# Layer 3's attention on TensorE: fp32 products replaced by fp32r products of high and low parts

## The edit

The score and the mix run in fp32r. The operands are split into a high part, which is the value rounded to fp32r, and a low part, which is the rest. A head has only 64 rows, so both parts of q stand on the two halves of the array's 128 rows, against the high part of k on both halves, and then against its low part: two matmuls accumulate the whole product. For the mix the high and low parts of v stand beside each other in 128 columns, and the high and low probabilities come one after the other; a fold matrix adds the halves when the result is turned back. ScalarE writes high parts, VectorE low ones, and DMAs copy parts of q and k to the other half. The score uses one pair of PSUM banks, the transposes two pairs in turn, and the mix comes six steps behind, ahead of the transposes. The reciprocals of the sums are worked out once for all tiles. The first round's Wq and Wk are loaded during layer 2's second matmul, the others as soon as their places come free.

```diff
-HALVES_B = ((0, 512), (512, N - 512))
+HALVES_P = ((0, 512), (512, NP - 512))
...
+        q_s = [place(f"q_{p}", [P, KD, N], FR, arena_at + n * KW) for n, p in enumerate(("even", "odd"))]
+        mixed_t = [place(f"mixed_{p}", [P, KD, N], F32, arena_at + n * KW) for n, p in enumerate(("even", "odd"))]
+        k_hi2 = [place(f"k_hi_{p}", [P, KD * N + 1], FR, arena_at + (2 + n) * KW) for n, p in enumerate(("even", "odd"))]
+        k_lo2 = [place(f"k_lo_{p}", [P, KD * N + 1], FR, arena_at + (4 + n) * KW) for n, p in enumerate(("even", "odd"))]
+        val = place("val", [T, NT, HEADS, P], FR, arena_at + 6 * KW)
+        turned_at_ = [arena_at + 6 * KW + NT * HEADS * P, annex_at + 2 * KD * D + PW]
+        turned_lo_at = [annex_at + 2 * KD * D, annex_at + 2 * KD * D + 2 * PW]
+        p_hi = [place(f"p_hi_{p}", [T, NT * N + 1], FR, turned_at_[n]) for n, p in enumerate(("even", "odd"))]
+        p_lo = [place(f"p_lo_{p}", [T, NT * N + 1], FR, turned_lo_at[n]) for n, p in enumerate(("even", "odd"))]
+        q_lo = place("q_lo", [P, KD, N], FR, turned_at_[1])
+        v_tmp = place("v_tmp", [T, NT, D], F32, turned_lo_at[1])
...
+            def load(to, name, l, sem_):
+                sp.dma_start(to, p3[name][l]).then_inc(sem_, 16)
...
+            sp.wait_ge(z_psum, 4 * KD)
+            load(w_qk[0], "Wq", 0, qk_in)
+            load(w_qk[1], "Wk", 0, qk_in)
+            sp.wait_ge(z_psum, 6 * KD)
+            load(w_vs[0], "Wv", 0, vs_in)
+            load(w_vs[1], "Ws", 0, vs_in)
+            load_biases(0)
...
+            for l in range(LAYERS):
+                uses = l * 4 * KD
+                sp.wait_ge(qk_lo, uses + 2 * KD)
+                for half, tile in ((0, q_s[0]), (1, q_s[1])):
+                    sp.dma_start(tile[(1 - half) * HD:(2 - half) * HD, :, :].bitcast(F32),
+                                 q_lo[half * HD:(half + 1) * HD, :, :].bitcast(F32)).then_inc(copies_in, 16)
+                sp.wait_ge(qk_lo, uses + 4 * KD)
+                for half in range(2):
+                    for tile in (k_hi2[half], k_lo2[half]):
+                        sp.dma_start(tile[(1 - half) * HD:(2 - half) * HD, 0:KD * N].bitcast(F32),
+                                     tile[half * HD:(half + 1) * HD, 0:KD * N].bitcast(F32)).then_inc(copies_in, 16)
+                if l + 1 < LAYERS:
+                    load(w_qk[0], "Wq", l + 1, qk_in)
+                    load(w_qk[1], "Wk", l + 1, qk_in)
+                    sp.wait_ge(vs_out, (l + 1) * 2 * NT)
+                    load_biases(l + 1)
+                    sp.wait_ge(mixed_part, l * STEPS + STEPS - NT)
+                    load(w_vs[0], "Wv", l + 1, vs_in)
+                    load(w_vs[1], "Ws", l + 1, vs_in)
+                else:
+                    sp.dma_start(mlp1, p3["W1"]).then_inc(mlp_in, 16)
+                    sp.wait_ge(score_psum, LAYERS * STEPS + 2)
+                    sp.dma_start(mlp2, p3["W2"]).then_inc(mlp_in, 16)
...
+                pe.wait_ge(copies_in, l * 96 + 96)
...
                 def score(n):
 
                     h, t = divmod(n, NT)
-                    pe.wait_ge(score_out, through(l * STEPS + n - 2))
-                    for at, m in HALVES_B:
-                        mm = t_.matmul(PS[0:T, n % 2 * 2 + at // 512, 0:m], q_t[h % 2][:, h // 2, t * T:(t + 1) * T],
-                                       k_t[:, h // 2, at:at + m], start=True, stop=True)
+                    pe.wait_ge(score_out, through(l * STEPS + n - 1))
+                    for part in (k_hi2, k_lo2):
+                        for at, m in HALVES_P:
+                            mm = t_.matmul(PS[0:T, at // 512, 0:m], q_s[h % 2][:, h // 2, t * T:(t + 1) * T],
+                                           part[h % 2][:, h // 2 * N + at:h // 2 * N + at + m],
+                                           start=(part is k_hi2), stop=(part is k_lo2))
                     mm.then_inc(score_psum, 1)
 
                 def turn(n):
 
                     pe.wait_ge(probs_out, through(l * STEPS + n))
-                    pe.wait_ge(turn_out, through(l * STEPS + n - 1))
+                    pe.wait_ge(turned_lo, through(l * STEPS + n - 2))
                     for st in range(NT):
-                        mm = t_.transpose(PS[0:T, 4 + st // 4, st % 4 * P:st % 4 * P + T],
+                        mm = t_.transpose(PS[0:T, 2 + n % 2 * 2 + st // 4, st % 4 * P:st % 4 * P + T],
                                           probs[:, n % 2, st * T:(st + 1) * T], identT)
                     mm.then_inc(turn_psum, 1)
...
                     if st == 0:
-                        pe.wait_ge(turn_out, through(l * STEPS + n + NT - 1))
-                        if h % 2 == 0 and h > 0:
-                            pe.wait_ge(pair_out, l * KD + h // 2)
-                    for at, m in HALVES_B:
-                        mm = t_.matmul(PS[:, 6 + at // 512, 0:m], val[:, st, h * P:(h + 1) * P],
-                                       probs_t[:, h % 2, st * N + at:st * N + at + m],
-                                       start=(h % 2 == 0 and st == 0), stop=(h % 2 == 1 and st == NT - 1))
+                        pe.wait_ge(val_lo, l * NT + NT)
+                        pe.wait_ge(turned_lo, through(l * STEPS + n + NT - 1))
+                        if h > 0:
+                            pe.wait_ge(mixed_out, l * HEADS + h)
+                    for part in (p_hi, p_lo):
+                        for at, m in HALVES_P:
+                            mm = t_.matmul(PS[:, 6 + at // 512, 0:m], val[:, st, h, :],
+                                           part[h % 2][:, st * N + at:st * N + at + m],
+                                           start=(st == 0 and part is p_hi), stop=(st == NT - 1 and part is p_lo))
                     mm.then_inc(mixed_part, 1)
 
                 score(0)
                 for n in range(STEPS):
                     if n + 1 < STEPS:
                         score(n + 1)
+                    if n >= MIX_LAG:
+                        mix(n - MIX_LAG)
                     turn(n)
-                    if n >= NT:
-                        mix(n - NT)
-                for n in range(STEPS - NT, STEPS):
+                for n in range(STEPS - MIX_LAG, STEPS):
                     mix(n)
                 pe.wait_ge(score_out, through(l * STEPS + STEPS - 1))
-                pe.wait_ge(pair_out, (l + 1) * KD)
+                pe.wait_ge(mixed_out, (l + 1) * HEADS)
+                pe.wait_ge(fold_ready, 1)
                 for t in range(NT):
-                    for j in range(KD):
-                        mm = t_.transpose(PS[0:T, t, j * P:(j + 1) * P], mixed_t[:, j, t * T:(t + 1) * T], ident[:, :])
+                    for h in range(HEADS):
+                        mm = t_.matmul(PS[0:T, t, h * HD:(h + 1) * HD], mixed_t[h % 2][:, h // 2, t * T:(t + 1) * T], fold,
+                                       start=True, stop=True)
                     mm.then_inc(heads_psum, 1)
...
+                for tiles, bias in ((q_s, bq_c), (k_hi2, bk_c)):
                     for m in range(KD):
                         for at, n in HALVES:
-                            act.wait_ge(proj, l * (4 * KD + 2 * NT) + use + 1)
-                            nc.scalar.activation(to[0:n_p, m, at:at + n], PS[0:n_p, use % 8, 0:n], ACT.Identity,
-                                                 bias=bias[0:n_p, m:m + 1]).then_inc(qk_out, 1)
+                            act.wait_ge(proj, l * PROJ + use + 1)
+                            for half in range(2):
+                                rows = slice(half * HD, (half + 1) * HD)
+                                to = tiles[half][rows, m, at:at + n] if tiles is q_s else (
+                                    tiles[half][rows, m * N + at:m * N + at + n])
+                                ins = nc.scalar.activation(to, PS[rows, use % 8, 0:n], ACT.Identity,
+                                                           bias=bias[rows, m:m + 1])
+                            ins.then_inc(qk_hi, 1)
                             use += 1
+                for t in range(NT):
+                    act.wait_ge(vs_out, l * 2 * NT + t + 1)
+                    nc.scalar.copy(val[:, t, :, 0:HD], by_head(v_tmp[:, t, :])).then_inc(val_hi, 1)
...
-                def keep_turned(n):
+                def keep_hi(n):
                     act.wait_ge(turn_psum, through(l * STEPS + n))
                     h, t = divmod(n, NT)
                     if t == 0 and h >= 2:
                         act.wait_ge(mixed_part, l * STEPS + n - NT)
-                    nc.scalar.copy(probs_t[:, h % 2, :].rearrange("p (s n) -> p s n", n=N)[:, :, t * T:(t + 1) * T],
-                                   two_banks(4, T, NT * P).rearrange("p (t n) -> p t n", n=P)[:, :, 0:T]
-                                   ).then_inc(turn_out, 1)
-
-                def keep_pair(j):
-
-                    act.wait_ge(mixed_part, l * STEPS + (j + 1) * 2 * NT)
-                    for at, m in HALVES_B:
```

(160 more changed lines are left out.)

97 lines of the change are left out of this document (35 added, 62 removed).

## What the kernel has to compute

```python
for l in range(2):
    q = (x @ Wq[l] + bq[l]).reshape(N, H, D)
    k = (x @ Wk[l] + bk[l]).reshape(N, H, D)
    v = (x @ Wv[l] + bv[l]).reshape(N, H, D)
    a = (q[dst] * k[src]).sum(-1) * scale
    amax = segment_max(a, dst);  e = exp(a - amax[dst])
    alpha = e / (segment_sum(e, dst)[dst] + 1e-16)
    agg = segment_sum(alpha[:, :, None] * v[src], dst).reshape(N, C)
    x = agg + (x @ Ws[l] + bs[l]) + enc          # enc: x on entry to layer 3
x = layer_norm(x, ln_g, ln_b)
x = relu(x @ W1 + b1) @ W2 + b2 + x
x = layer_norm(x, ln_g, ln_b)
return x + enc
```

## The kernel as it stood

| | |
|---|---|
| median of 3 runs | 1606.81 us |
| the profiled execution | 1610.63 us, span 1608.8 us |
| TensorE busy | 1386.4 us, 86% of the span |
| VectorE busy | 751.1 us, 47% |
| ScalarE busy | 570.2 us, 35% |
| chain of work that ended last | PE 73%, DVE 13%, ACT 6% |
| attention, 1200 to 1240 us: TensorE, VectorE, ScalarE busy | 39.96, 13.58, 20.60 of 40 us |
| granted TensorE clock, 1200 to 1240 us, and 1490 to 1500 us (TensorE idle) | 1.00 and 0.59 |

### Profiler output for the unedited kernel

One profiled execution on the slowest core, in us unless ns is written; L12 is line 12 of the kernel. 1 busy time (PEld: TensorE's weight loads), 2 busy tenths in 40 slices (PEclk: granted clock), 3 DMA queues, 4 the chain that ended last, 5 costly groups with the idle time before them and its releaser, 6 DMA issues.

```text
span 1608.8 us, 19533 instructions
## 1 busy us (share of the span) xinstructions
PE 1386.4 (86%) x6308; PEld 957.6 (60%) x6308; DVE 751.1 (47%) x1437; ACT 570.2 (35%) x1203; POOL 191.1 (12%) x204
## 2 busy tenths in 40 slices
PE   4687799999999999629999988939899799999493
PEld 4566678788888878415555556636466464566351
DVE  5778524443444345448888872131333312332604
ACT  2455523222222222016666662321255320554110
POOL 0100000000000000037666750000000000000000
PEclk9899989999999999759999999959999999999797
DMA  3000001011101101347666740040300001100000
GB/s 105 28 1 1 1 33 65 33 56 41 65 32 35 62 32 53 112 121 200 189 194 189 202 137 1 0 136 0 118 1 1 0 0 54 51 0 0 0 1 32
DMA packets 47190, 95.93 MB, mean 60 GB/s; under 512 B 27036, under 2 KB 27164, under 8 KB 43414
## 3 DMA queue, kind: packets, MB, share of 16 engines
q1 hardware_dynamic: 34085, 52.35, 9.8%
q0 software_dynamic: 13040, 42.74, 9.2%
HBM read 92.51 MB, written 2.56 MB: 59 GB/s over the span
## 4 chain that ended last, share of the span: by engine, by line
PE 73%; DVE 13%; ACT 6%; issue 3%; DMA 3%; DVEq 0%; SPq 0%; POOL 0%; POOLq 0%; ACTq 0%; PEldq 0%
PE PS L510 14%; PE PS L654 12%; PE PS L1561 5%; PE PS L1540 5%; PE PS L1515 4%; PE PS L1526 4%; PE PS L1190 4%; PE PS L1549 3%; PE PS L553 3%; PE PS L1260 2%; PE PS L1599 2%; DVE arena L1340 2%; PE PS L1592 2%; PE PS L1250 2%; PE PS L622 2%
## 5 line engine op out<-in xcount | busy, mean ns | idle before, releaser
L1131 POOL DMA_INDIRECT arena<-x_plus_b_e,src_now x163 | 163.4, 1003 | 73.7 <-issue 36.5
L553 PE MATMUL PS<-keyed,hot_src 125*128 125x286 bf16 (+21 forms) x1215 | 112.4, 250 | 36.8 <-DVE hot_src L900 18.5
L510 PE MATMUL PS<-mat_hi,x_hi 128*125 128x512 f32 x340 | 137.2, 404 | 7.1 <-DVE mat_lo L807 4.3
L510 PE MATMUL PS<-mat_lo,x_hi 128*125 128x512 f32 x340 | 136.2, 400 | 0.0
L510 PE MATMUL PS<-mat_hi,x_lo 128*125 128x512 f32 x340 | 135.6, 399 | 0.0
L828 DVE TENSOR_TENSOR h_tmp<-PS,b_row 125x512 f32<-125x512 f32 x80 | 55.3, 692 | 171.7 <-PE PS L510 171.7
L1340 DVE TENSOR_TENSOR arena<-PS,arena 125x512 f32<-125x512 f32 x163 | 112.3, 689 | 40.3 <-PE PS L1177 35.2
L1709 DVE CUSTOM_DVE_ANT_0 arena<-PS,pairs 125x625 f32<-125x625 f32 x80 | 64.7, 808 | 142.2 <-PE PS L1540 141.9
L1625 ACT ACTIVATE arena<-arena 125x625 f32<-125x625 f32 x80 | 65.4, 817 | 179.0 <-DVE arena L1713 179.0
L553 PEld LDWEIGHTS PS<-keyed,hot_src 125*128 125x128 bf16 x1215 | 91.3, 100 | 58.1 <-ACT PS L721 22.6
L1190 PE MATMUL PS<-arena,hot_dst 125*125 125x512 f32 x184 | 98.7, 629 | 6.4 <-DVE hot_dst L1363 6.4
(11 more groups left out here) (194 smaller groups left out, 2410.0 us busy)
## 6 DMA issues: line engine op xcount, KB each, us to landing
xT<-in_L_W_rel SPq DMA_DIRECT2D x16, 1024.0 KB, 4.9
annex<-in_L_W SPq DMA_DIRECT2D x4, 2048.0 KB, 9.8
xT<-in_edge_attr SPq DMA_DIRECT2D x83, 62.5 KB
b_row<-in_L_b_rel SPq DMA_DIRECT2D x16, 250.0 KB
arena<-x_plus_b_e,src_now POOLq DMA_INDIRECT x163, 3.8
xN<-in_x SPq DMA_DIRECT2D x2, 1250.0 KB
annex<-in_L_Wq SPq DMA_DIRECT2D x2, 1024.0 KB
annex<-in_L_Wk SPq DMA_DIRECT2D x2, 1024.0 KB
```

The source lines that it names most:

```text
L510: mm = nc.tensor.matmul(PS[0:T, bank, :], a[:, at:at + T], b[:, k, :], start=(k == 0 and n == 0), stop=(k == KD - 1 and n == 2))
L553: mm = nc.tensor.matmul(PS[:, use % BANKS, (a - lo) * COEF:(z - lo) * COEF], hot_src[:, c % RING, st, :], keyed[:, c % RING, a - base:z - ...
L1131: g.indirect_dma_start(out=x_src[:, j, :], out_offset=None, in_=xb_rows, in_offset=bass.IndirectOffsetOnAxis(ap=src_now[:, half, j:j + 1], ...
```

## Measured

Faster: a run takes 5.0% less time than it did.

The changed kernel took 1526.26 us, the median of 4 runs (1522.28 to 1529.99); the kernel before took 1607.21 us, the median of 4. The ratio is 0.9501, with a 95% interval of 0.947 to 0.9532: 81 us less. The forecast was 1512 us, with a range of 1494 to 1540.

The account below looks back on a forecast made before the run. The prediction took TensorE to set the attention's pace, with VectorE and the score's bank loop close behind; 1606.8 us less 73 for the steps, 13.4 for the weight wait and 8 for the tails gave 1512 us, 8 times in 10 between 1494 and 1540.

Parts of the forecast that it names:

- The step of the attention: Layer 3's attention, per head and row tile: 2.88 us falls to 1.97, 0.91 saved, 80 x 0.91 = 73 us.
- TensorE's work: Layer 3's attention: score and mix at 0.56 to 0.70 us each, transposes 0.61, so a step of 1.75 to 2.0 us.
- the loop of score, mask and next score: Layer 3's attention, score with one pair of banks: score, mask and two hand-overs take 0.65 + 0.9 + about 0.3 us.
- The first weights: Start of layer 3: TensorE's 13.45 us wait for the first weights goes, taken as 13.4 us in the sum.
- The tails: End of each of the two attention rounds in layer 3: shorter by some 4 us, 8 us in all.
- cheaper last mixes: End of each attention round: one of two reasons given for the tail getting some 4 us shorter.
- reciprocals worked out once and earlier: End of each attention round: the other reason given for the tail getting some 4 us shorter.
- The sum: Whole kernel: 1606.8 - 73 (steps) - 13.4 (weight wait) - 8 (tails) = 1512 us.

## Afterwards

### Why the forecast was nearly right, and where it was not

The change made the kernel 81 us faster, from 1607.2 to 1526.3 us. The main cause is the arithmetic of score and mix: with both as one fp32 product of the high parts and all else of the change kept, the kernel took 1575.9 us, so fp32r is worth 49.6 us even though it doubles the matmuls (56.2 us if the attention alone is compared). A product over 625 columns cost TensorE 1.07 us in fp32, its two fp32r parts together about 0.7. The Trainium skill, FP8 and Floating Point Precision, section TensorE Precision Notes, counts four passes through the array for true fp32 and lists a reduced-precision fp32. The trace agrees in direction: one fp32r part takes 0.34 us from start to start, 3.1 times less than the fp32 product.

**The step of the attention.** The forecast said that 2.88 us a step would become 1.97, 73 us over 80 steps. The 34 steps of round 1 that hold a mix went from 98.86 to 68.36 us, or from 2.91 to 2.01 on average, 0.90 a step where 0.91 was forecast. The forecast gave all of it to the arithmetic; in fp32 the order alone is worth about 12 us. In the kernel before, the transposes of a step waited for ScalarE's copy of those before them. With only the mix moved ahead of the transposes, the old fp32 kernel took 1596.2 us beside 1607.8 for the kernel before, and its step was 2.70 us. What the order gives once the products are fp32r was not measured by itself.

**What sets the new step.** The forecast named TensorE's work first and the loop of score, mask and next score, at an estimated 1.85 us, as coming close. The loop takes 1.98 us and sets the step: 1.11 from the start of a score to its mask and 0.87 from there to the next score. Without the low part of the mix, TensorE had 0.34 us a step less to do, waited 0.34 us for the mask instead, and the step stayed at 1.98 us. Without the low part of the score, which shortens the loop too, the step was 1.65 us, again the length of the loop, and VectorE had no idle time left. TensorE's own work is 1.92 us: the complete kernel needs that for a step that follows a delayed one and waits for nothing. So the forecast had the order of the two wrong, and that its 1.97 was met is in part luck: it lies near the upper end of its 1.75 to 2.0 for TensorE, and the loop is 0.13 us longer than its estimate. The complete kernel shows TensorE busy for 39.95 of 40 us (1160 to 1200), which looks like its limit; the one without the mix's low part shows 37.45. The Trainium skill, Perfetto Trace Analysis, section Identifying the Most-Contended Engine, says that matmul busy time is not a good measure of how close TensorE is to its roofline, because pipelined matmuls look smaller in the trace. The trace agrees that it is a poor measure, though here it made TensorE look the limit: a sixth of its work, 0.34 of 1.92 us, could go with no gain in the step.

**The first weights.** The forecast took off the whole wait of 13.45 us, and it fell to 0.80. But the early place of the loads is not why. With the loads back behind layer 2's last matmul the kernel took 1527.8 us, no more than the changed one. With the row loads ahead of them again and TensorE waiting for everything, it took 1537.6 us and the wait was 13.45 us as of old. So what took the wait away is that Wq and Wk go first and that TensorE waits for these two alone; the two were put back together, not each by itself. Issued late but first, Wk lands after 7.1 us, before TensorE wants it.

**The tails: the step that failed.** The forecast took 8 us off for shorter ends of the rounds: cheaper last mixes, and reciprocals worked out once and earlier. The ends after the attention got 4.49 us longer in round 1 and 1.21 shorter in round 2, 3.3 us longer in all. Two things were left out. First, the heads are turned back by 40 fold matmuls at 0.22 us, 8.8 us, where 20 transposes took 2.45 us, and VectorE now waits for TensorE. Where the clock stayed at 1.00, without the mix's low part, round 1's end took 10.51 us after 11.74 in the kernel before: of the 3.5 us a round that the reciprocals took there (5 x 0.71), only 1.2 are gained. The Trainium skill, Perfetto Trace Analysis, section Transposes, asks that transposes be done as such and not as standard matmuls. The trace agrees on the price, 0.22 us for a fold matmul and 0.12 for a transpose, though the fold also adds the two halves. Second, the granted clock fell from 1.00 to 0.50 during round 1's fold, and the matmuls then started every 0.42 us; that round's end took 16.23 us. The same matmuls and vector work took 10.51 us at 1.00, so the fall cost 5.7 us. The MLP, too, began at a lower clock (0.65 in its first 5 us, and 1.00 without the mix's low part), and it took 97.55 us where it took 95.76 without the mix's low part. Besides, the cheaper last mixes were counted twice: they are among the 80 steps already.

**The sum.** In layer 3 alone the forecast was 94 us less and the traces show 78.3. The attention, from the first score to the turning back, gave 66.5 us and not 73. Nearly all that is missing lies at the start of each round: in round 1 the five steps before the first mix went from 11.30 to 10.55 us and gave 0.75 us, where the forecast has 5 x 0.91 = 4.6. The tails missed by 8 + 3.3 us, the MLP by 1.8. In favour, and not forecast, the projections got 3.5 us shorter. In round 1 that belongs to the weight wait: with the wait back they took 70.85 us and began at a granted clock of 0.58 (the first 4 us), without it 69.34 us at 1.00. In round 2 the kernel before began them at 0.50 and the changed one at 1.00.

Open: why the clock fell in that fold. The runs with the complete arithmetic differ: it fell in the traces of the changed kernel and of the late loads (16.21 us), not in that with the one wait (10.99 us), with the same attention before it and the same two gaps of TensorE ahead of the fold, 1.18 and 0.77 us.

### What to carry to other kernels

When a change makes several things at once, put each back alone: here fetching the first weights early was worth nothing, while loading them ahead of the rows and waiting for two of them alone was together worth 10 us, and moving the mix ahead of the transposes, in fp32, 12. When TensorE's work per step is cut, work out the loop through the buffers as well, from measured starts with the hand-overs in it: at 39.95 of 40 us busy TensorE was not the limit here. A stage that only turns results back may become the longest part of a tail when it grows from transposes to matmuls.

### What the runs showed of the hardware

The hand-overs are larger than the instructions suggest. A score of 0.72 us from its start to that of the next matmuls reaches the mask after 1.11 us, and the mask's 0.81 us release the next score after 0.87. An fp32r part of 512 and 114 columns takes mostly 0.34 to 0.35 us from start to start in the attention. Two matmuls of 512 columns start 0.23 us apart in layer 0, so the 114 columns add 0.11 us, twice their share of columns, 0.23 x 114 / 512 = 0.05 us. The extra lies between the starts of the long and the short one, 1160.04 and 1160.33 us in the changed kernel; the next part starts at 1160.39. And the granted clock can fall while TensorE has back-to-back work: the fold had begun 2.7 us earlier and had no gap since, after the two gaps of 1.18 and 0.77 us ahead of it.
